# Edge-message kernel: order of the splits, four hidden buffers, window sums two blocks at a time, third message term on GpSimd

## The diff under test

- The window sums of two blocks stand next to each other on TensorE, after the first layer of the later block: M1(b), M2(b-1), M1(b+1), AGG(b-2), AGG(b-1), M2(b). `psA` and `summed` have two buffers for it, and the branch for further windows is taken once for a pair, after the first quarter of M2(b).
- The third term of the message is subtracted on GpSimd (MSG_LOW), ahead of the gather for the block two further on, instead of on VectorE.
- The full copy of the hidden layer has four buffers instead of two.
- On ScalarE the split of the next edges stands ahead of the hidden layer's two copies; on VectorE the next transpose stands between the two `pre` additions and the message's second term, and E_LO comes ahead of HID_LO.

```diff
@@ -110,7 +110,6 @@
         eT = sb("eT", [P, KF, EB])
         eT_hi = [sb(f"eT_hi{i}", [P, KF, EB], F32R) for i in range(2)]
         eT_lo = [sb(f"eT_lo{i}", [P, KF, EB], F32R) for i in range(2)]
-        hid = sb("hid", [P, 2, EB])
         hid_hi = [sb(f"hid_hi{i}", [P, KH, EB], F32R) for i in range(2)]
         hid_lo = [sb(f"hid_lo{i}", [P, KH, EB], F32R) for i in range(2)]
         hg = [sb(f"hg{i}", [P, J, F]) for i in range(2)]
...
@@ -125,10 +124,14 @@
         part_id = sb("part_id", [P, 1])
         part_i = sb("part_i", [P, 1], I32)
         part_q = sb("part_q", [P, 1])
-        summed = sb("summed", [P, FQ])
+        summed = [sb(f"summed{i}", [P, FQ]) for i in range(2)]
         ident = sb("ident", [P, P])
         dst_i = sb("dst_i", [P, 2, EB], I32)
         dst_f = sb("dst_f", [P, 2, EB])
+
+        hid_01 = sb("hid_01", [P, 2, EB])
+        hid_23 = dst_i[:, :, :].bitcast(F32)
+        hid = [hid_01[:, 0, :], hid_01[:, 1, :], hid_23[:, 0, :], hid_23[:, 1, :]]
 
         src_i, src_f = (
             h_sb[:, 4 * n:4 * n + 4, :].rearrange("p t f -> p (t f)").rearrange("p (c e) -> p c e", c=2)
...
@@ -163,8 +166,7 @@
 
         psH = [bank(f"psH{i}", [P, EB]) for i in range(3)] + psT[0:1]
         psM = [bank(f"psM{q}", [P, 2, F]) for q in range(2)]
-        psA = bank("psA", [P, PIECES, FQ])
-        H_BANK = [0, 1, 2, 3]
+        psA = [psT[1][:, 0:PIECES * FQ].rearrange("p (c f) -> p c f", c=PIECES), bank("psA", [P, PIECES, FQ])]
         src_banks = [psM[q][:, :, :].rearrange("p a b -> p (a b)") for q in range(2)]
         dst_banks = [psT[k][:, :] for k in range(KF)]
 
...
@@ -377,12 +379,18 @@
                 nc.gpsimd.tensor_tensor(lo[:, :, :], staged(stage, k), hi[:, :, :].bitcast(F32), ALU.subtract
                                         ).then_inc(wlo_done, 1)
 
+            def MSG_LOW(b, par, sets=J):
+
+                pool.wait_ge(mmid_done, 2 * b + 2)
+                nc.gpsimd.tensor_tensor(msg[par][:, 0:sets, 2, :], msg[par][:, 0:sets, 1, :],
+                                        msg_top[par][:, 0:sets, 1, :], ALU.subtract).then_inc(mlo_done, 2)
+
             w_lo(0, hg[0], KF, *w1["e"])
             w_lo(1, hg[1], KH, *w2["e"])
 
             for m in range(KH):
                 pool.wait_ge(hfull_done, m + 1)
-                nc.gpsimd.tensor_tensor(hid_lo[0][:, m, :], hid[:, m % 2, :],
+                nc.gpsimd.tensor_tensor(hid_lo[0][:, m, :], hid[m],
                                         hid_hi[0][:, m, :].bitcast(F32), ALU.subtract).then_inc(hlo_done, 1)
 
             pool.wait_ge(small_in, 80)
...
@@ -399,7 +407,10 @@
             gather(1, 0, 1, wait=False)
             with pool.Fori(0, (BLOCKS - 2) // 2) as i:
                 for par in range(2):
+                    MSG_LOW(2 * i + par, par)
                     gather(2 * i + 2 + par, i + 1, par)
+            MSG_LOW(BLOCKS - 2, 0)
+            MSG_LOW(BLOCKS - 1, 1, JL)
 
 
         @block.tensor
...
@@ -448,6 +459,8 @@
                         last = nc.tensor.matmul(ps, hid_lo[par][:, k, c], hi[:, k, :],
                                                 start=False, stop=(k == KH - 1))
                     last.then_inc(m2_done, 1 if j + 1 < sets else 1 + J - sets)
+                    if j == 0 and after_one is not None:
+                        after_one()
 
             extra = pe.alloc_register("pe_further_windows")
             pe.reg_mov(extra, 0)
...
@@ -456,26 +469,32 @@
 
                 for j in range(sets):
                     for t in range(P // Q):
-                        last = nc.tensor.matmul(psA[t * Q:(t + 1) * Q, :, :], s[:, j, :],
+                        last = nc.tensor.matmul(psA[par][t * Q:(t + 1) * Q, :, :], s[:, j, :],
                                                 msg_top[par][:, j, :, t * FQ:(t + 1) * FQ],
                                                 start=(j == 0), stop=(j == sets - 1), tile_position=(0, t * Q))
                 return last
 
-            def AGG(b, par, first=False, sets=J):
-                more = pe.value_load(win_row[0:1, bass.ds(4 * b + 1, 1)], min_val=0, max_val=NW - 1)
-                before = pe.snap(extra, min_val=0, max_val=BLOCKS * NW)
+            def further(b):
+
+                return pe.value_load(win_row[0:1, bass.ds(4 * b + 1, 1)], min_val=0, max_val=NW - 1)
+
+            def so_far():
+
+                return pe.snap(extra, min_val=0, max_val=BLOCKS * NW)
+
+            def AGG(b, par, before=None, sets=J):
                 pe.wait_ge(mlo_done, 2 * b + 2)
                 pe.wait_ge(sel_done, b + 1)
 
-                if not first:
-                    pe.wait_ge(added, b)
+                if before is not None:
+
+                    pe.wait_ge(added, b - 1)
                     pe.wait_ge(addedx, before + 1)
                 sum_window(par, sel[par], sets).then_inc(agg_done, 1)
-                return before, more
-
-            def AGGX(b, par, state, sets=J):
-
-                before, more = state
+
+            def AGGX(b, par, more, sets=J):
+
+                before = so_far()
                 with pe.If(more > 0):
                     with pe.Fori(1, more + 1) as w:
                         pe.wait_ge(added, b + 1)
...
@@ -496,25 +515,40 @@
             M1(2, 0, "e")
             M2(1, 1, "e")
             pe.wait_ge(wrow_in, 16)
-            state = AGG(0, 0, first=True)
-            AGGX(0, 0, state)
-
+            more = further(0)
+            AGG(0, 0)
+            AGGX(0, 0, more)
+
+            any_more = pe.alloc_register("pe_any_further_window")
             with pe.Fori(0, LOOP) as i:
-                for u in range(2):
-                    b = 2 * i + 3 + u
-                    M1(b, 1 - u, "e")
-                    state = AGG(b - 2, 1 - u)
-                    M2(b - 1, u, "e")
-                    AGGX(b - 2, 1 - u, state)
+                b = 2 * i + 3
+                M1(b, 1, "e")
+                M2(b - 1, 0, "e")
+                more_1, more_0, before = further(b - 2), further(b - 1), so_far()
+                pe.reg_add(any_more, more_1, more_0)
+                pair_more = pe.snap(any_more, min_val=0, max_val=2 * NW)
+                M1(b + 1, 0, "e")
+                AGG(b - 2, 1, before)
+                AGG(b - 1, 0, before)
+
+                def rest():
+
+                    with pe.If(pair_more > 0):
+                        AGGX(b - 2, 1, more_1)
+                        AGGX(b - 1, 0, more_0)
+
+                M2(b, 1, "e", after_one=rest)
             b = BLOCKS - 1
+            more, before = further(b - 2), so_far()
             M1(b, 1, "e", sets=JL)
-            state = AGG(b - 2, 1)
+            AGG(b - 2, 1, before)
             M2(b - 1, 0, "e")
-            AGGX(b - 2, 1, state)
+            AGGX(b - 2, 1, more)
             M2(b, 1, "e", sets=JL)
             for par, sets in ((0, J), (1, JL)):
-                state = AGG(b - 1 + par, par, sets=sets)
-                AGGX(b - 1 + par, par, state, sets)
+                more, before = further(b - 1 + par), so_far()
+                AGG(b - 1 + par, par, before, sets)
+                AGGX(b - 1 + par, par, more, sets)
 
             pe.wait_ge(wlo_done, 3)
             for g in range(GROUPS + 1):
...
@@ -565,11 +599,11 @@
                 for m in chunks:
                     act.wait_ge(m1_done, 4 * b + m + 1)
                     n = sets * P
-                    nc.scalar.activation(hid_hi[par][:, m, 0:n], psH[H_BANK[m]][:, 0:n], ACT.Relu,
+                    nc.scalar.activation(hid_hi[par][:, m, 0:n], psH[m][:, 0:n], ACT.Relu,
                                          bias=b1[kind][:, m:m + 1])
-                    if first < 2 or m >= 2:
-                        act.wait_ge(hlo_done, 4 * b + m - 1)
-                    nc.scalar.activation(hid[:, m % 2, 0:n], psH[H_BANK[m]][:, 0:n], ACT.Relu,
+                    if first < 2:
+                        act.wait_ge(hlo_done, 4 * b + m - 3)
+                    nc.scalar.activation(hid[m][:, 0:n], psH[m][:, 0:n], ACT.Relu,
                                          bias=b1[kind][:, m:m + 1]).then_inc(hfull_done, 1)
 
             def MSG_HI(b, par):
...
@@ -640,8 +674,8 @@
             with act.Fori(0, LOOP) as i:
                 for u in range(2):
                     b = 2 * i + 3 + u
+                    E_HI(b + 1, u)
                     HIDDEN(b, 1 - u, "e")
-                    E_HI(b + 1, u)
                     MSG_HI(b - 1, u)
             b = BLOCKS - 2
 
...
@@ -722,27 +756,22 @@
                     if m == 0 and not first:
                         dve.wait_ge(m2_done, 4 * b - 4)
                     n = sets * P
-                    nc.vector.tensor_tensor(hid_lo[par][:, m, 0:n], hid[:, m % 2, 0:n],
+                    nc.vector.tensor_tensor(hid_lo[par][:, m, 0:n], hid[m][:, 0:n],
                                             hid_hi[par][:, m, 0:n].bitcast(F32), ALU.subtract).then_inc(hlo_done, 1)
 
-            def MSG(b, half, par):
+            def PRE(b, half, par):
```

(125 more changed lines are left out.)

## What the kernel has to compute

```python
def mlp2(x, W1, b1, W2, b2):
    return jax.nn.relu(x @ W1 + b1) @ W2 + b2        # 256 -> 512 -> 256

h = jnp.maximum(_layernorm(x, axis=-1), 0.0)
e = mlp2(edge_attr_256, We1, be1, We2, be2)          # 82500 x 256
msg = jax.nn.relu(h[src] + e)
out_h = jax.ops.segment_sum(msg, dst, num_segments=2500)
return x + mlp2((1.0 + eps[0]) * h + out_h, Wn1, bn1, Wn2, bn2)
```

## Baseline

| quantity | value |
| --- | --- |
| median of 3 runs | 2049.42 us (2049.03 to 2050.78) |
| profiled execution, its own time | 2050.63 us |
| span of its trace | 2048.8 us |
| PE busy | 1997.9 us, 98% |
| DVE busy | 1637.3 us, 80% |
| ACT busy | 1220.5 us, 60% |
| POOL busy | 849.5 us, 41%, of it 796.9 us in 648 gathers |
| M1, 24 matmuls (L431 to L433), each in the record | 0.40 us |
| M2, 48 matmuls (L446 to L448), each in the record | 0.28 us |
| transpose of a block of edges, DVE L700, mean | 1.238 us |
| split of a block of edges, DVE L708, mean | 1.219 us |
| chain that ended last | PE 95% of the span, DVE 2% |

### Profiler output for the unedited kernel

The page is one execution under the profiler, slowest core; times in us unless marked ns, Lnnn a source line. Parts: engine busy times, 40 slices in busy tenths (PEclk is TensorE's granted clock), DMA queues, the critical chain, the costliest instruction groups (busy, mean ns, idle before and its releaser), DMA issues.

```text
span 2048.8 us, 45776 instructions
## 1 busy us (share of the span) xinstructions
PE 1997.9 (98%) x14584; PEld 1740.9 (85%) x14585; DVE 1637.3 (80%) x2412; ACT 1220.5 (60%) x1847; POOL 849.5 (41%) x828
## 2 busy tenths in 40 slices
PE   4899999999999999999999999999999999999969
PEld 4788888888888888888888888888888888888858
DVE  9788888788788888878888887887888888788875
ACT  4665665666566566566656656665665665666544
POOL 4543443444444344444434444444443444444410
PEclk9999999999999999999999999999999999999989
DMA  7455554444444444444444444444444444444322
GB/s 176 108 106 104 95 100 94 82 87 94 85 84 91 90 82 88 96 82 85 93 88 83 91 92 82 87 92 87 84 92 90 82 88 95 83 85 94 69 62 81
DMA packets 396737, 186.03 MB, mean 91 GB/s; under 512 B 363684, under 2 KB 375024, under 8 KB 396722
## 3 DMA queue, kind: packets, MB, share of 16 engines
q1 hardware_dynamic: 362962, 99.03, 26.8%
q0 software_dynamic: 31104, 84.98, 17.5%
q10 hardware_dynamic: 2656, 1.84, 0.4%
HBM read 177.95 MB, written 5.19 MB: 89 GB/s over the span
## 4 chain that ended last, share of the span: by engine, by line
PE 95%; DVE 2%; DMA 1%; SPq 1%; issue 0%; ACT 0%; ACTq 0%; POOL 0%; DVEq 0%; POOLq 0%
PE psM L446 17%; PE psM L448 15%; PE psM L447 15%; PE psH L433 11%; PE psH L431 11%; PE psH L432 11%; PE psT L433 4%; PE psT L431 4%; PE psT L432 4%; PE psA L459 4%; DVE xh L863 1%; DMA xh<-in_x_dram 0%; DMA h_rows<-h_sb 0%; DVE acc L944 0%; SPq L276 0%
## 5 line engine op out<-in xcount | busy, mean ns | idle before, releaser
L369 POOL DMA_INDIRECT hg<-h_rows,idx_now x648 | 796.9, 1230 | 281.6 <-issue 154.0
L446 PE MATMUL psM<-w2e_hi,hid_hi 128*128 128x256 f32 x2580 | 741.1, 287 | 7.0 <-DVE pre L733 7.0
L447 PE MATMUL psM<-w2e_lo,hid_hi 128*128 128x256 f32 x2580 | 724.7, 281 | 0.0
L448 PE MATMUL psM<-w2e_hi,hid_lo 128*128 128x256 f32 x2580 | 724.6, 281 | 0.0
L579 ACT ACTIVATE msg<-pre 128x512 f32<-128x512 f32 x322 | 203.4, 632 | 547.6 <-DVE pre L733 547.6
L725 DVE TENSOR_TENSOR hid_lo<-hid,hid_hi 128x512 fp32r<-128x512 f32 x664 | 439.8, 683 | 105.5 <-ACT hid L572 104.9
L446 PEld LDWEIGHTS psM<-w2e_hi,hid_hi 128*128 128x128 f32 x2580 | 486.8, 189 | 33.5 <-issue 33.5
L744 DVE TENSOR_TENSOR msg<-msg 128x1024 f32<-128x1024 f32 x324 | 395.4, 1220 | 141.1 <-ACT msg L579 123.6
L447 PEld LDWEIGHTS psM<-w2e_lo,hid_hi 128*128 128x128 f32 x2580 | 487.3, 189 | 0.0
L448 PEld LDWEIGHTS psM<-w2e_hi,hid_lo 128*128 128x128 f32 x2580 | 487.0, 189 | 0.0
L572 ACT ACTIVATE hid<-psH,b1e 128x512 f32<-128x512 f32 x486 | 331.5, 682 | 149.9 <-DVE hid_lo L725 149.9
(11 more groups left out here) (113 smaller groups left out, 1625.7 us busy)
## 6 DMA issues: line engine op xcount, KB each, us to landing
e_in<-in_edge_attr_dram SPq DMA_DIRECT2D x644, 128.0 KB, 4.1
hg<-h_rows,idx_now POOLq DMA_INDIRECT x648, 3.6
h_rows<-h_sb SPq DMA_DIRECT2D x5, 512.0 KB, 3.0
h_sb<-xh SPq DMA_DIRECT2D x16, 160.0 KB, 4.9
out_dram<-pre SPq DMA_DIRECT2D x9, 256.0 KB, 2.1
xh<-in_x_dram SPq DMA_DIRECT2D x4, 512.0 KB, 7.1
hg<-in_x_dram SPq DMA_DIRECT2D x4, 512.0 KB, 4.2
hg<-in_L_gnn_We_dram ACTq DMA_DIRECT2D x4, 128.0 KB, 2.7
```

What stands on the lines that cost most here:

```text
L369: pool.indirect_dma_start(out=hg[par][:, j, :], out_offset=None, in_=htab, in_offset=bass.IndirectOffsetOnAxis(ap=idx_now[par][:, j:j + 1] ...
L446: nc.tensor.matmul(ps, hid_hi[par][:, k, c], hi[:, k, :], start=(k == 0), stop=False)
L447: nc.tensor.matmul(ps, hid_hi[par][:, k, c], lo[:, k, :], start=False, stop=False)
L448: last = nc.tensor.matmul(ps, hid_lo[par][:, k, c], hi[:, k, :], start=False, stop=(k == KH - 1))
```

## Forecast, written ahead of the run

TensorE, 98% busy, was taken to bound the kernel. Saved switches of 24 us less 12 us of waits, with 2 us gained at the start and 2 lost at the end, gave 2037 us, range 2022 to 2112.

## Timing with the edit

Run time stayed within half a per cent, up by 0.21%.

The kernel after takes 2053.74 us, the median of 16 runs (2051.32 to 2055.14), against 2049.41 us before (16 runs, 2047.76 to 2051.85). The ratio is 1.0021 with a 95% interval of 1.0013 to 1.0028: slower by 4.3 us, a fifth of a per cent. The span of the profiled execution grew from 2048.8 to 2052.3 us.

A forecast was written before the change was run, and what follows sets the result against it.

The forecast's parts named there:

- TensorE as the bound: Whole kernel: TensorE is 98% busy and 95% of the chain that ended last; other engines count only if they delay it.
- the saving of half the switches at 0.30 us a pair: TensorE's window sums: pairing them saves one switch in two, 79 pairs at 0.30 us, 24 us.
- The wait of the second sum: Second window sum of a pair: 5.85 us of chain against 5.8 of room, waiting 0.05 to 0.2 us, 4 to 16 in all.
- The strongest way to the other side: GpSimd and VectorE hold each other up: 1.2 us in each of 79 pairs, 2120 us; held nearly as likely, slower 0.40.
- VectorE lighter by 1.28 us a block: VectorE, without the message's third term: 1.28 us a block lighter and not in the way.
- The start: Start of the kernel, ahead of the loop of pairs: gains about 2 us.
- The end: End of the kernel, after the loop of pairs: loses 2 us.

## Afterwards

### Why the prediction was wrong

The forecast was 2037 us, 12 us faster; the kernel came out 4.3 us slower. The main cause: pairing the window sums saves 0.30 us a pair, and in every pair the second sum waits about 0.32 us for the third term of its message on GpSimd, which VectorE's split of the next edges holds up for 0.88 us. With that split moved behind the hidden layer's split the kernel took 2029.2 us; with the third term back on VectorE it took 2029.3 us. The kernel before, run beside them, took 2050.8 us. So the gain of 24 us was there and was given back in the same place. The 4 us beyond that come from the start.

- **TensorE as the bound, and the saving of half the switches at 0.30 us a pair.** Right, in kind and size. With the wait gone the loop of 79 pairs took 1860.9 us against 1884.7 before, 0.30 us a pair. A sum that follows another costs 0.35 us, where a visit of its own costs 0.65; that difference accounts for the whole gain, so the other reorderings and the extra buffers add nothing that shows. The Trainium skill, "TensorEngine Tiling (Array Packing)", Key Properties, says that a change of tiling mode drains TensorE. The 0.30 us agree with that, though no run shows a drain by itself.

- **The wait of the second sum, forecast as 0.05 to 0.2 us a pair, 12 us in all (5.85 us of chain against 5.8 of room).** This is the step that failed: it was 0.32 us a pair, 24.5 us in all. From the start of the last addition to the second sum the kernel after has 6.17 us (1025.56 less 1019.39). Addition, transpose, second term and the first handover took 3.35 us, against 3.31 in the forecast. The third term was priced at 2.44 us, from GpSimd's fp32 operations of as many columns. Alone it takes 1.89, less than that; but VectorE's split had begun 0.21 us before it, and it took 2.77. The sum left that hold out. Had the term run free, 5.3 us of chain would have fitted into 5.8 of room, as it did (5.24 us) once the split was moved. A sum already 0.05 us over its room, on a chain that four engines pass through, was no basis for a net gain.

- **The strongest way to the other side, named as the two engines holding each other up behind the second term, 1.2 us a pair and 2120 us.** The mechanism was the true one, its size was not. (Its 2120 us lay outside the stated range, which ended at 2112; and the 3.5 us that it gave a subtraction with a strided bf16 operand had no row behind it: measured 1.89.) The hold is what is left of the split when GpSimd arrives (0.88, not 1.2), the free length of the term is 0.55 us shorter than the price in the sum, and so a pair loses 0.32 us. It should have gone into the sum, not beside it: the diff puts the split directly behind the second term. Which of the two gets in first is a matter of tenths of a microsecond that only the trace shows: here the split by 0.21 us, in the other half of the pair, where it waits for ScalarE, GpSimd by 0.07 us. The Trainium skill, "SBUF — State Buffer", Who interferes with whom, says that VectorE and GpSimd share one pair of ports under an exclusive lock held for a whole instruction, which a VectorE instruction with two SBUF inputs takes when the GpSimd one reads SBUF, and one with a single input, outside VectorE's two-port modes, doesn't. The traces agree: in 2.77 and 2.90 us whoever came second waited until the other was done, to within 0.15 us, while the transpose (one input, 1.24 us) ran beside GpSimd's subtraction (1.90) and neither was longer.

- **VectorE lighter by 1.28 us a block.** Wrong for the changed kernel: VectorE was busy 1651 us against 1637 before, since its records contain the time for which GpSimd held it up. With the term back on it, it was busy 1620 us. In the kernel before, the same move did lighten VectorE, by 71 us (1566 against 1637) and not by some 200, and bought no time: ratio 0.9996 (0.9987 to 1.0006).

- **The start, forecast 2 us shorter, without a row for it.** It is 4.5 us longer in the traces, of which the runs tie some 4 to one order. VectorE now does all four hidden splits of block 2, which wait for ScalarE until 65.5 us, before the first addition to `pre`, which in the kernel before started at 63.3, as soon as its gathered rows had come. TensorE's second layer of block 1 needs that addition, and the loop starts late. With the addition put first again the kernel took 2049.95 us, 0.9999 of the kernel before. The forecast did not follow VectorE's queue there.

- **The end, forecast 2 us longer, also without a row.** From M1 of the last block on, the kernel after takes 1.8 us less (89.9 us against 91.7). The four kernels of the experiments lie between, at 90.0 to 91.0 us, one execution each, so part of it may be chance; the cause stays open.

The sum with the measured terms: 23.8 us saved, 24.5 lost to the wait, 4.5 lost at the start, 1.8 back at the end, about 3.5 us slower in the spans (4.3 in the medians). Against the forecast of 12 us faster the wait makes up some 12.5 us of the miss and the start 6.5; the end goes 3.8 the other way.

### What to carry to other kernels

Before moving an elementwise operation from VectorE to GpSimd, look at which VectorE instruction will be running when it starts and which will come right behind it. Here, where both read two operands from SBUF, the second to start waited for the rest of the first, and the order in VectorE's queue decided which that was. With VectorE waiting for ScalarE at that moment, or with a transpose there, GpSimd was not held up. Where a switch on TensorE is saved by bringing a consumer closer to its producer, measure what remains between the two as distances between starts, or look at the waits of the weight loads, since the records of matmuls overlap and hide most of the wait.

### What the runs showed of the hardware

- A record contains the time for which the other engine held it up: the same subtraction on GpSimd shows 1.89 or 2.77 us, the same split on VectorE 1.22 or 2.90. The idle time printed behind the two long ones (2.58 and 0.23 us) is waiting for their inputs and comes on top. Busy time that rises after work was taken away is the sign.
- The subtraction on GpSimd with a bf16 operand of every second element takes 1.89 us for 1024 columns, less than the 2.35 to 2.52 us of the fp32 ones in these traces; no run tells why. The Trainium skill, "GPSIMD Engine Reference", 3.1, puts a two-input operation at about 2.6 cycles an element of a clock of 1.2 GHz; worked out from the page, an estimate, that is 2.2 us. The measured times lie on either side of it.
- The small index copy on GpSimd behind the subtraction took 0.89 us on average after the change and 0.19 before. With the term back on VectorE it took 0.19 again. In the first of these lines VectorE's held-up split, from 1011.32 to 1014.22, is what runs beside it:

```profile
1013.09 1.18 POOL L365 COPY idx_now<-src_col 128x4 int32 x1
1025.46 0.64 POOL L365 COPY idx_now<-src_col 128x4 int32 x1
```

- A window sum of sixteen small matmuls (128x192, bf16) that follows another one starts 0.35 us behind it when nothing waits, though the record of all sixteen is 0.53 us long.
